# Local attention scores on the two row halves of TensorE, without a zero-padded query tile, and with reordered steps

### Which function is being tuned?

```python
def _L0_ffn_ref(x, wqkv, ...):               # 8 heads of 64, window 64, two layers
    def _layer(x, ...):
        qkv = shift_token(x) @ wqkv
        q, k, v = jnp.split(qkv, 3, axis=-1)      # to heads: 8 x 64
        q = l2norm(q) * qs
        k = l2norm(k) * ksc
        q, k = rotary_xpos(q, k)
        # windows of 64 rows look at themselves and at the window before
        sim = jnp.einsum('bhwid,bhwjd->bhwij', bq, bk)
        sim = jnp.where(mask, -jnp.finfo(sim.dtype).max, sim)
        attn = jax.nn.softmax(sim, axis=-1)
        o = jnp.einsum('bhwij,bhwjd->bhwid', attn, bv)
        x = x + o @ wo
        h = layernorm(shift_token(x)) * lg + lb
        a, g = jnp.split(h @ w1 + b1, 2, axis=-1)
        return x + (a * gelu(g)) @ w2 + b2
    for l in range(2):
        x = _layer(x, ...)
    return x

xn = _layernorm(x)
s = _L0_attn_ref(xn, ...)      # full attention, 8 query heads, one key/value head
return x + s * silu(_L0_ffn_ref(xn, ...))
```

### What was edited?

- Transposed queries are no longer copied into a zero-padded tile, but into `qT`, laid out as they come, with one copy in place of two. `qz` and its zero fill go.
- `scores` is one step per tile. For every pair of heads the even head is computed from partitions 0 to 63 into the first bank of `psY`, and the odd head from partitions 64 to 127 into the second, in turns. So a unit of maximum, exp, weights, probs, values and take is now the even or the odd heads of a tile; the rows of `wo` are permuted on the host to fit.
- In the projections of the first tile of a layer, 64 of the output rows are written as two matmuls of 32 columns of weights each.
- `SCHEDULE` is another order of the steps. Its first two lines are shown.

```diff
-    fill.2 fill.1 xstats.0 xstats.1 xroot.0 xroot.1 xnorm.0 turnx.0 lanes.0 early.0 project.0 nroot.0 xnorm.1
-    square.0 raw.0 acopy.0 project.1 turnx.1 raw.1 table.0 lengths.0 sine.0 sine.1 root.0 xstats.2 lanes.1
+    xstats.0 xroot.0 xnorm.0 fill.2 xstats.1 xroot.1 xnorm.1 fill.1 turnx.0 turnx.1 early.0 nroot.0 lanes.0
+    lanes.1 early.1 table.0 project.0 raw.0 square.0 project.1 project.2 raw.1 acopy.0 projectv.0 lengths.0
...
-        qz = sb("qz", [P, 2, LATER, P])
+        qT = sb("qT", [P, 2, PAIRS, P])
...
-            pool.memset(qz[:, :, :, :], 0.0)
...
-                        need(act, f_scores, before(u))
-                        act.activation(qz[0:HALF, u % 2, 0:LATER:2, :], q_ps[0:HALF], ACT.Copy)
-                        act.activation(qz[HALF:P, u % 2, 1:LATER:2, :], q_ps[HALF:P], ACT.Copy)
+                        o = output_of(n)
+                        need(act, f_scores, o - 1)
+                        act.activation(qT[:, o % 2, pairs, :], q_ps, ACT.Copy)
...
                 elif kind == "maximum":
-                    dve.wait_ge(f_scores, attended(u))
-                    need(dve, f_exps, before(u))
+                    dve.wait_ge(f_scores, u // 2 + 1)
+                    need(dve, f_exps, u - 1)
...
-                        PE.matmul(dst[HALF:P], rows(HALF, P), w[:, s, :, :], **one)
-                        PE.matmul(dst[EXTRA:HALF], rows(EXTRA, HALF), w[:, s, :, :], **one)
+                        for lo in (P - EXTRA, HALF, EXTRA):
+                            PE.matmul(dst[lo:lo + EXTRA], rows(lo, lo + EXTRA), w[:, s, :, :], **one)
                         PE.matmul(dst[0:EXTRA, q], rows(-EXTRA, 0), w[:, s, 1, :], **one)
                         final = PE.matmul(dst[0:EXTRA, k], rows(0, EXTRA), w[:, s, 1, :], **one)
...
                 elif kind == "scores":
-                    _, f, s = UNITS[u]
-                    pe.wait_ge(f_qkT, u + 1)
+
+                    n = tile_at(2 * u)
+                    pe.wait_ge(f_qkT, 2 * u + 2 if u < TILES else 2 * u + 3)
                     pe.wait_ge(arrived["masks"], 16)
-                    m = 2 if f == 1 else 1
-                    PE.matmul(heads(psY[:, u % 2, :], LATER), identb, masks[:, m:m + 1, :].to_broadcast([P, LATER, P]),
-                              start=True, stop=False, skip_group_check=True)
-                    for h in range(LATER):
-                        cols = slice(h * P, (h + 1) * P)
-                        q, keys = qz[:, u % 2, h, :], kT[:, tile_of(u), s * 2 + h // 2, :]
-                        acc = dict(start=False, stop=(h == LATER - 1), skip_group_check=True)
-                        mixed = keys.rearrange("p (s n) -> p s n", n=HALF)[:, 0:3:2, :]
-                        PE.matmul(psY[0:HALF, u % 2, cols], q[:, 0:HALF], mixed, **acc)
-                        final = PE.matmul(psY[HALF:P, u % 2, cols], q[:, HALF:P], keys[:, 0:P], **acc)
+                    m = 2 if n % TILES == 1 else 1
+                    for r in range(2):
+                        PE.matmul(heads(psY[:, r, :], LATER), identb, masks[:, m:m + 1, :].to_broadcast([P, LATER, P]),
+                                  start=True, stop=False, skip_group_check=True)
+                    for k in range(PAIRS):
+                        cols = slice(k * P, (k + 1) * P)
+                        acc = dict(start=False, stop=(k == PAIRS - 1), skip_group_check=True)
+                        for r in range(2):
+                            rows = slice(r * HALF, (r + 1) * HALF)
+                            q, keys = qT[rows, u % 2, k, :], kT[rows, n, k, :]
+                            mixed = keys.rearrange("p (s n) -> p s n", n=HALF)[:, 0:3:2, :]
+                            PE.matmul(psY[0:HALF, r, cols], q[:, 0:HALF], mixed, **acc)
+                            final = PE.matmul(psY[HALF:P, r, cols], q[:, HALF:P], keys[:, 0:P], **acc)
                     final.then_inc(f_scores, 1)
```

More of the change, by code:

```diff
@@ L13 @@
 SCHEDULE = [(step.split(".")[0], int(step.split(".")[1])) for step in """
-    fill.2 fill.1 xstats.0 xstats.1 xroot.0 xroot.1 xnorm.0 turnx.0 lanes.0 early.0 project.0 nroot.0 xnorm.1
-    square.0 raw.0 acopy.0 project.1 turnx.1 raw.1 table.0 lengths.0 sine.0 sine.1 root.0 xstats.2 lanes.1
-    square.1 projectv.0 lengths.1 acopy.1 cosine.0 cosine.1 early.1 project.2 rotate.0 rotate.1 keep.0 q.0
-    project.3 square.2 qsq.0 root.1 norm.0 square.3 qlen.0 table.1 norm.1 raw.2 T.0 project.4 xroot.2 T.1
@@ new lines @@
+    xstats.2 acopy.1 square.1 project.3 lengths.1 sine.0 sine.1 keep.0 root.0 cosine.0 root.1 table.1 cosine.1
+    square.2 xroot.2 q.0 rotate.0 qsq.0 norm.0 raw.2 nroot.1 T.0 rotate.1 sine.2 raw.3 sine.3 norm.1 project.4
+    square.3 cosine.2 copyqk.0 projectv.1 keep.1 T.1 fill.3 copyqk.1 lengths.2 xnorm.2 scores.0 qlen.0 aturn.2
+    acopy.2 maximum.0 exp.0 lengths.3 maximum.1 kv.0 exp.1 project.5 rotate.2 root.2 root.3 fill.4 cosine.3
+    square.4 ksq.0 rotate.3 weights.0 probs.0 weights.1 probs.1 copyprobs.0 norm.2 values.0 qroot.0 klen.0
@@ new lines @@
+    copyprobs.1 values.1 take.0 take.1 kroot.0 norm.3 T.2 T.3 qunit.0 qT.0 copyqk.2 copyqk.3 qTcopy.0 raw.4
+    kunit.0 scores.1 maximum.2 maximum.3 raw.5 kvals.0 q.1 table.2 exp.2 exp.3 square.5 output.0 lengths.4
+    residual.0 kT.0 sine.4 projectv.2 qsq.1 weights.2 weights.3 probs.2 probs.3 cosine.4 sine.5 copyprobs.2
+    copyprobs.3 keep.2 qlen.1 rotate.4 values.2 values.3 take.2 take.3 lengths.5 cosine.5 kTcopy.0 fill.1
+    root.4 root.5 output.1 residual.1 shift.0 norm.4 mstats.0 ascores.0 ascores.1 aexp.0 ascores.2 mroot.0
@@ new lines @@
+    qroot.1 aexp.1 ascores.3 rotate.5 norm.5 T.4 table.3 aexp.2 aexp.3 ascores.4 copyqk.4 T.5 mnorm.0 turnh.0
+    ascores.5 aexp.4 ascores.6 copyh.0 up.0 aexp.5 gelu.0 copyqk.5 up.1 qunit.1 ascores.7 gelu.1 qT.1 qTcopy.1
+    gate.0 up.2 gelu.2 add.1 scores.2 gate.1 gate.2 table.4 maximum.4 maximum.5 down.0 store.0 aexp.6 aexp.7
+    exp.4 ascores.8 ascores.9 turnx.2 early.2 lanes.2 exp.5 weights.4 add.2 weights.5 avalues.0 avalues.1
+    avalues.2 project.6 project.7 raw.6 square.6 probs.4 probs.5 project.8 aexp.8 aexp.9 lengths.6 copyprobs.4
@@ new lines @@
+    table.5 ascores.10 raw.7 copyprobs.5 ascores.11 avalues.3 add.3 add.4 add.5 aexp.10 avalues.4 square.7
+    values.4 square.8 add.7 sine.6 cosine.6 root.6 take.4 avalues.5 avalues.6 avalues.7 values.5 collect.0
+    join.0 add.9 ascores.12 aexp.11 take.5 sine.7 rotate.6 norm.6 sums.0 raw.8 ascores.13 invert.0 output.2
+    aexp.12 ascores.14 residual.2 T.6 shift.1 mstats.1 spread.0 aexp.13 aexp.14 divide.0 ascores.15 add.10
+    copyqk.6 ascores.16 sine.8 rowscores.0 lengths.7 lengths.8 avalues.8 avalues.9 rowmax.0 mroot.1 rowexp.0
@@ new lines @@
+    aexp.15 avalues.10 avalues.11 avalues.12 aexp.16 mnorm.1 turnh.1 copyh.1 ascores.17 projectv.3
+    rowweights.0 rowturn.0 aexp.17 add.11 add.12 up.3 ascores.18 add.13 keep.3 ascores.19 cosine.7 rowcopy.0
+    up.4 cosine.8 avalues.13 add.15 gelu.3 gelu.4 rotate.7 avalues.14 avalues.15 rowvalues.0 root.7 gate.3
+    collect.1 norm.7 up.5 gate.4 root.8 rotate.8 projectv.4 T.7 gelu.5 gate.5 down.1 rowtake.0 join.1 sums.1
+    rowoutput.0 norm.8 store.1 aexp.18 aexp.19 add.17 ascores.20 invert.1 turnx.3 ascores.21 early.3 lanes.3
@@ new lines @@
+    spread.1 rowresidual.0 divide.1 aexp.20 aexp.21 project.9 T.8 alinear.0 add.18 copyqk.7 project.10 raw.9
+    square.9 copyqk.8 scores.3 cosine.9 lengths.9 square.10 ystats.0 ascores.22 avalues.16 add.19 maximum.6
+    maximum.7 add.20 keep.4 projectv.5 raw.10 exp.6 sine.9 lengths.10 exp.7 avalues.17 sine.10 avalues.18
+    root.9 root.10 avalues.19 aexp.22 avalues.20 ascores.23 aexp.23 weights.6 probs.6 yroot.0 cosine.10
+    weights.7 rotate.9 ascores.24 keep.5 probs.7 ascores.25 copyprobs.6 copyprobs.7 rotate.10 aexp.24 values.6
@@ new lines @@
+    add.21 values.7 take.6 take.7 ascores.26 output.4 norm.9 aexp.25 aexp.26 norm.10 T.9 T.10 copyqk.9
+    copyqk.10 residual.4 shift.2 ynorm.0 mstats.2 add.23 ascores.27 mroot.2 ascores.28 aexp.27 aexp.28 mnorm.2
+    scores.4 turnh.2 maximum.8 avalues.21 avalues.22 ascores.29 join.2 copyh.2 maximum.9 exp.8 up.6 avalues.23
+    exp.9 aexp.29 up.7 add.25 gelu.6 collect.2 gelu.7 add.26 add.27 weights.8 probs.8 weights.9 ascores.30
+    ascores.31 probs.9 sums.2 gate.6 gate.7 invert.2 up.8 copyprobs.8 copyprobs.9 values.8 values.9 gelu.8
@@ L57 @@
+    gate.8 spread.2 divide.2 down.2 take.8 take.9 store.2 output.5 ogain.0 residual.5 avalues.24 aexp.30
+    add.28 avalues.25 add.29 aexp.31 shift.3 mstats.3 avalues.26 mroot.3 add.31 avalues.27 avalues.28
+    avalues.29 avalues.30 otanh.0 avalues.31 collect.3 mnorm.3 join.3 turnh.3 copyh.3 sums.3 invert.3 up.9
+    up.10 spread.3 gelu.9 gelu.10 gate.9 up.11 divide.3 oput.0 gelu.11 gate.10 alinear.1 gate.11 down.3
+    ystats.1 store.3 yroot.1 ynorm.1 ogain.1 otanh.1 oput.1
 """.split()]
@@ L347, in need @@
                 eng.wait_ge(counter, count)
[L349 to L355, removed]
```

(55 more changed lines are left out.)

### What does the profiler show before the change?

One profiled execution on the slowest core, in us unless ns is written; L12 is line 12 of the kernel. 1 busy time (PEld: TensorE's weight loads), 2 busy tenths in 40 slices (PEclk: granted clock), 3 DMA queues, 4 the chain that ended last, 5 costly groups with the idle time before them and its releaser, 6 DMA issues.

```text
span 141.9 us, 3000 instructions; the slowest of 8 cores (136.7 to 141.9 us)
## 1 busy us (share of the span) xinstructions
PE 124.3 (88%) x996; PEld 76.6 (54%) x998; DVE 99.2 (70%) x224; ACT 94.6 (67%) x252; POOL 88.1 (62%) x94
## 2 busy tenths in 40 slices
PE   6809988999919999999899898999999999899860
PEld 2201233585517777666534575574767767657550
DVE  2530799999594877691765988558989778467663
ACT  4000778697855898978838937688989379962710
POOL 6442599999969054982066989972972484286010
PEclk9965899999995999999999999999999999999999
DMA  4899999330000003000000000203000000000000
GB/s 81 145 224 251 337 290 292 99 78 3 2 0 5 0 0 74 5 0 0 0 0 5 2 0 7 62 12 74 5 18 18 0 5 0 2 0 14 9 0 21
DMA packets 4847, 7.58 MB, mean 53 GB/s; under 512 B 672, under 2 KB 2720, under 8 KB 4832
## 3 DMA queue, kind: packets, MB, share of 16 engines
q1 hardware_dynamic: 4832, 7.39, 20.4%
HBM read 5.82 MB, written 0.13 MB: 42 GB/s over the span
## 4 chain that ended last, share of the span: by engine, by line
PE 33%; POOL 28%; issue 15%; DVE 8%; ACT 7%; DMA 6%; SPq 1%; POOLq 1%; ACTq 0%; DVEq 0%
POOL rot L535 7%; POOL pool_sum L527 6%; DMA wqkv_sb<-in_wqkv 6%; POOL rn L497 5%; PE psY L1095 5%; PE psV L991 5%; PE psS L976 3%; POOL q_rn L497 2%; POOL table L516 2%; PE psX L1051 2%; ACT pr L641 2%; PE psZ L1072 2%; PE psX L1193 2%; ACT p L584 2%; POOL frs L497 2%
## 5 line engine op out<-in xcount | busy, mean ns | idle before, releaser
L527 POOL TENSOR_TENSOR pool_sum<-pool_sum,p 128x512 f32<-128x512 f32 x16 | 21.2, 1324 | 4.5 <-ACT p L584 2.8
L497 POOL TENSOR_TENSOR rn<-ss,neg_half 128x8 f32<-128x8 f32 x11 | 19.8, 1810 | 6.7 <-DVE ss L817 6.6
L535 POOL TENSOR_TENSOR rot<-raw,table 128x256 f32<-128x256 f32 x22 | 18.2, 847 | 7.6 <-ACT raw L599 7.4
L584 ACT ACTIVATE p<-psS 128x512 f32<-128x512 f32 x32 | 18.3, 613 | 4.6 <-PE psS L976 2.5
L976 PE MATMUL psS<-qT,kT 128*128 128x512 f16 x64 | 17.9, 380 | 0.2 <-ACT p L584 0.2
L641 ACT ACTIVATE pr<-psY,less 128x128 f32<-128x128 f32 x40 | 14.1, 379 | 4.2 <-DVE less L837 4.2
L991 PE MATMUL psV<-p,a_values 128*64 128x256 f32 x128 | 14.9, 383 | 0.0
L816 DVE TENSOR_REDUCE ss<-sq 128x8 f32<-128x512 f32 x11 | 7.4, 674 | 7.1 <-ACT sq L604 7.1
L604 ACT ACTIVATE sq<-psX 128x512 f32<-128x512 f32 x11 | 6.8, 620 | 7.6 <-PE psX L1054 7.0
L1095 PE MATMUL psY<-kT,qz 128*64 128x128 f32 x80 | 11.7, 293 | 0.0
L1096 PE MATMUL psY<-kT,qz 128*64 128x128 f32 x80 | 11.7, 293 | 0.0
(11 more groups left out here) (183 smaller groups left out, 308.5 us busy)
## 6 DMA issues: line engine op xcount, KB each, us to landing
wqkv_sb<-in_wqkv SPq DMA_DIRECT2D x2, 768.0 KB, 9.8
v_mix<-v_own SPq DMA_DIRECT2D x11, 128.0 KB, 2.3
w_sb<-in_w SPq DMA_DIRECT2D x1, 682.0 KB, 8.8
qk_scale<-in_scales SPq DMA_DIRECT2D x2, 256.0 KB, 7.9
wo_sb<-in_wo SPq DMA_DIRECT2D x2, 256.0 KB, 9.3
rope<-in_rope SPq DMA_DIRECT2D x1, 384.0 KB, 9.8
w_sb<-in_w SPq DMA_DIRECT2D x1, 384.0 KB, 9.8
x_in<-in_x SPq DMA_DIRECT2D x2, 128.0 KB, 3.0
```

Of the source, the lines that this page charges most:

```text
L497: pool.tensor_tensor(dst, src, neg_half[:, 0:src.shape[1]], ALU.pow).then_inc(roots_done, 1)
L527: pool.tensor_tensor(pool_sum[:, :], before_it, p32[:, u % RING, :], ALU.add).then_inc(a_pool_added, 1)
L535: final = pool.tensor_tensor(dst[:, :, :, a:a + hd], src[:, :, :, c:c + hd], sines[:, :, :, a:a + hd], ALU.mult)
L584: act.activation(p32[:, u % RING, :], psS[:, u % 2, :], ACT.Exp, scale=ATT_SCALE).then_inc(a_exps, 1)
```

### How long did it take before?

| what | before |
|---|---|
| time, median of 3 runs (lowest, highest) | 144.01 us (143.71, 144.41) |
| the profiled execution's own time | 143.67 us |
| span in the profile, slowest core (all cores) | 141.9 us (136.7 to 141.9) |
| TensorE, matmuls | 124.3 us busy, 88% |
| TensorE, loads of weights | 76.6 us, 54% |
| VectorE | 99.2 us, 70% |
| ScalarE | 94.6 us, 67% |
| GpSimd | 88.1 us, 62% |
| TensorE busy, 0 to 15 us, 15 to 30, 30 to 45 | 9.70, 13.50, 11.76 us |
| TensorE busy, 45 to 60, 60 to 75, 75 to 90 | 14.88, 14.29, 14.24 us |
| TensorE busy, 90 to 105, 105 to 120, 120 to 135 | 15.00, 14.79, 13.83 us |
| the chain of waits, largest shares | TensorE 33%, GpSimd 28%, issue 15%, VectorE 8%, ScalarE 7%, DMA 6% |
| arrival of the first layer's projection weights | 10.4 us |
| zero fill of `qz`, on GpSimd | 0.96 us, at 1.5 us |

### Did it help?

Faster: a run takes 6.5% less time than it did.

The changed kernel takes 134.62 us (median; the lowest 134.48), the kernel before 143.86 us in the same session. The ratio is 0.935, with a 95% interval of 0.931 to 0.939, so 9.2 us are gone.

What follows compares the result with a forecast made beforehand. TensorE was taken as nearly saturated from 45 to 135 us, the first 40 us as hanging on the first weights' arrival, then GpSimd. 144.0 - 2.0 - 1.5 - 0.2 = 140.3 us, range 137.0 to 143.7 us.

Steps and rivals of the forecast that it cites:

- the first tile's projections: Start of the kernel: four overlapping 32-column pieces leave one stretch where there were two, GpSimd starting about 1.8 us earlier; 2.0 us.
- the TensorE time of the scores: Scores: four pieces together on two row halves save 0.4 to 0.87 us a tile; 3 us counted, half reaching the end, 1.5 us.
- the copies: ScalarE loses one 0.38 us copy in each of ten units; being busy 67%, counted as 0.2 us.
- the reordering: At the start, puts second normalization and turn ahead of the weights, within the 2.0 us; as a risk, reordered steps leave TensorE waiting.
- The rival, that one scores step per tile makes the first unit and TensorE wait: First unit's maxima and exponentials start about 1.5 us later in five tiles; without row-half overlap 146 us; slower overall given 0.11.

### Why was the prediction wrong?

Forecast were 140.3 us (137.0 to 143.7); measured 134.62 us. The direction was right and the size off by 5.7 us, outside the range.

**The main cause, and the step that failed.** The prediction summed the first tile's projections (2.0 us), the TensorE time of the scores of which "half reaches the end" (1.5 us) and the copies (0.2 us), and gave the reordering no term: it appeared as something that helped the start, and as a risk. That is the step that failed. The runs show that most of the gain belongs to the new order and the shorter work together. The kernel before takes 144.06 us beside these runs; with the new order alone it took 142.01 us, with the new matmuls, copies and scores step alone 143.52 us, with both 134.62 us. So of the 9.2 us, 2.0 and 0.5 come singly, and about 6.7 only when both are there at once.

**How they work together.** The new order puts the second tile's whole attention ahead of the full attention's first piece, its first exponential. The table has when that exponential started, and what was left from there to the end of the span, on the eight cores of one execution each:

| kernel | first exponential | from there to the end |
|---|---|---|
| before | 44.3 to 49.3 us | 92.4 to 92.7 us |
| new order alone | 48.4 to 50.2 us | 88.4 to 88.5 us |
| new matmuls, copies and scores step alone | 45.6 to 49.2 us | 92.8 to 93.4 us |
| both | 46.6 to 48.4 us | 84.2 to 84.4 us |
| both, old order behind the copy of the full attention's keys | 45.8 to 48.1 us | 90.8 to 92.6 us |
| both, old order up to that copy | 51.0 to 55.5 us | 84.0 to 84.2 us |

The new order alone takes 4.1 us out of the second part but puts work into the first, which then ends later. The shorter work alone takes nothing out of the second part: TensorE has 4.7 us less to do from 46 us on (83.7 for 88.4 us) and is idle 4.9 us more (12.4 for 7.5). With both, the moved work fits into the first part, the shortened work is not lost to waits in the second, and the second falls by 8.2 us. From 46 to 120 us TensorE is busy 96% of the time in the changed kernel (98% before), so the end follows from what is left to it there. The order has to hold on both sides. With the new order up to the copy of the full attention's keys and the old one behind it, the kernel took 141.7 us: the second tile was finished early, and its output projection then waited behind three pieces of the full attention (50.9 us in place of 45.5). With the old order first and the new one behind, it took 140.9 us, as the first exponential came late.

**The clock, which the forecast did not have.** In the old order TensorE's granted clock fell between 25 and 46 us, to 0.92 of the full one over the stretch, on seven of eight cores (and on all eight with the new matmuls in the old order); in the new order it was 1.00 on all eight, with the old matmuls too. Single cores with the full clock throughout (mean 0.999 to 1.000) took 136.7 us before, 136.9 with the new order alone and 130.8 with both. So the 2.0 us of the order alone seem to be the clock's. Of the 9.2 us, 5.9 (136.7 - 130.8) are there without it, and up to 3.3 may be its (an estimate from single cores, whose weights also arrived at different times). No run isolates the clock.

**The two projections at the start: 2.0 us forecast.** The mechanism held, and the size too: with one 64-column piece and then 32-column pieces again in both layers, the rest being the changed kernel, it took 137.30 us, 2.7 us more, of which 0.8 us lay behind the first exponential, where layer 1's row unit is projected. That unit had no term; about 1.9 us (2.7 less 0.8) are the start. The forecast did not see that this depends on ScalarE's order. With the new matmuls in the old order the start's second projection was complete at 13.1 us and its copy started at 16.7 us, as before the change, because the copy stood behind one that waited for a DMA.

**The overlap of the row halves: 1.5 us forecast.** It works fully: four pieces start every 0.11 us where two did, and a tile's scores fell from twice 1.1 us to 1.1 us, at the upper end of what was thought possible; the loads of weights did not bind. The Trainium skill, TensorEngine Tiling (Array Packing), section Key Properties, says that different tiles of the array can load weights and multiply in parallel; the trace agrees, with four pieces starting within 0.02 us. Issued one half after the other, which gives back 0.5 us a tile, the kernel took 136.56 us, 1.9 us more: three quarters of the TensorE time, not half of it, reached the end. The term was mis-sized in both factors, and by the share measured it would be near 4 us in the new order (an estimate: 5 tiles x 1.1 us x 0.76).

**The copies: 0.2 us forecast.** ScalarE went from 94.6 to 89.7 us busy. What that is worth alone was not isolated. Giving back all of the body in the new order costs 7.4 us (142.01 against 134.62), of which the projections are 2.7 and the half of the scores' overlap 1.9; the other 2.8 us are the rest of that overlap, the copies, the zero fill and the single step per tile, undivided.

**The rival, that one scores step per tile makes the first unit and TensorE wait.** In the old order it did show: with the new matmuls, copies and scores step there, TensorE waited 3.2 us in four waits for the copy of a tile's second unit, where the kernel before has no such wait. In the changed kernel the matmuls have no wait of note for that copy, and the first tile's two maxima start at 26.5 and 27.9 us, before at 27.6 and 30.0 us (slowest cores). So the mechanism is real and the new order is laid out around it; the time of 146 us did not come.

### What carries over to other kernels?

Where engines follow one fixed order of steps, time taken out of some steps is worth little until the order is made anew around them: here the same new matmuls, copies and scores step were worth 0.5 us in the old order and 7.4 us in the new. Read a reorder as a term of its own: list which steps cross from the saturated stretch into the one with idle time, and whether the next steps behind them in every engine's order can use the lead. A half of a good order is not half of its gain, so judge it whole. Split the span at a landmark that every variant has, here the first exponential of the full attention, and look at all cores: behind it the eight cores agreed within 0.3 us before and after the change, while ahead of it they lay up to 5 us apart.

### What did the runs show of the hardware that was not expected?

- A matmul of 64 columns of weights and one of 32 columns did not overlap, although they write different partitions: the 64-column piece ran 1.94 us at half the clock and the 32-column pieces started at its end. Four of 32 columns all overlapped. The Trainium skill, TensorEngine Tiling (Array Packing), section Key Properties, says that a change of tiling mode drains the engine, which fits; no run here tells that from another cause.
- Matmuls for the second row half began 0.3 us before the last of the first half that stand ahead of them (96.01 and 96.32 us), so issuing one half after the other instead of alternating them gave back only half of the overlap. The order in the program was no fence here between pieces on different parts of the array.
- The granted clock fell right after idle time. On the slowest core of the kernel before, TensorE waited 3.0 us until 41.9 us; right behind it the scores' pieces came every 0.21 us in place of 0.11, which is its lower level, 1.2 for 2.4 GHz, and from 46 us on at the full pace again. The stretch from 25 to 46 us had 0.92 of the full clock, in the changed kernel 1.00. The wait alone does not decide it: two cores of the kernel before waited 1.9 us there, and one of them kept the full clock while the other did not.
